# 48 extra TensorE products ahead of the output layer's step for the last three tiles of a sequence

### What does this kernel compute?

```python
h = layernorm(x)
q, k, v = h @ WQ.T, h @ WK.T, h @ WV.T
scores = (q @ k.T) / 32
masked = where(tril(scores) == 0, -inf, scores)
x = x + layernorm(softmax(masked) @ v)
n = simple_rms_norm(layernorm(x))
scale = 127 / clip(max(|n|, per row), 1e-5)
xq = clip(round(n * scale), -128, 127) / scale
x = x + layernorm(xq @ (w_int8 * weight_scale).T + bias)
```

### Which lines change?

Ahead of the first half of `dense`, for the last three tiles of each sequence, TensorE waits until bank 4 has been read for the tile before, and then multiplies 48 times a 128 x 128 identity with 512 columns of `wf` into bank 4. Each such product overwrites the one before, and the first product of `dense` overwrites the last. After them comes the wait for `qt`, as before.

```diff
+    N_IDLE = 48
     N_TAIL = 3
...
         def dense(s, i, h):
             if i == 0:
                 T.wait_ge(g_wf, EC * (s + 1))
+            if i >= NCH - 3 and h == 0:
+
+                wait_empty(T, "FF", s, i, 0)
+                for _ in range(N_IDLE):
+                    T.matmul(PS[4], ident_b, wf[:, 0:512], start=True, stop=True)
             T.wait_ge(qt_in, 16 * (s * NCH + i + 1))
             wait_empty(T, "FF", s, i, h)
             for j in range(EC):
```

### What does the profiler show before the change?

The page is one execution under the profiler, slowest core; times in us unless marked ns, Lnnn a source line. Parts: engine busy times, 40 slices in busy tenths (PEclk is TensorE's granted clock), DMA queues, the critical chain, the costliest instruction groups (busy, mean ns, idle before and its releaser), DMA issues.

```text
span 1685.7 us, 21523 instructions; the slowest of 8 cores (1674.4 to 1685.7 us)
## 1 busy us (share of the span) xinstructions
PE 1582.1 (94%) x7552; PEld 732.1 (43%) x7552; DVE 711.1 (42%) x1478; ACT 371.4 (22%) x697; POOL 143.9 (9%) x125
## 2 busy tenths in 40 slices
PE   7989999999999999999837999999999999999992
PEld 3434444444444444444313444444444444444440
DVE  4432223221135566565464222221114655656663
ACT  4432222221112112121232222231011211122111
POOL 0000000000000111110121000000010111101111
PEclk9999999999999999999978999999999999999996
DMA  8598675642442334535742655674343343434232
GB/s 235 154 263 209 168 195 165 181 141 94 122 121 68 82 96 100 111 89 160 118 131 88 191 145 152 162 183 126 91 143 81 74 110 78 115 80 108 77 77 61
DMA packets 230250, 216.90 MB, mean 129 GB/s; under 512 B 177792, under 2 KB 177792, under 8 KB 230144
## 3 DMA queue, kind: packets, MB, share of 16 engines
q1 hardware_dynamic: 220928, 181.96, 42.7%
q0 software_dynamic: 9216, 33.56, 6.4%
HBM read 130.55 MB, written 41.94 MB: 102 GB/s over the span
## 4 chain that ended last, share of the span: by engine, by line
PE 76%; DMA 9%; DVE 8%; issue 4%; ACT 2%; POOL 1%; SPq 1%; DVEq 0%; ACTq 0%; POOLq 0%
PE ps L666 6%; PE ps L667 6%; PE ps L668 6%; PE ps L684 6%; PE ps L686 6%; PE ps L685 6%; PE ps L720 6%; PE ps L650 6%; PE ps L651 6%; PE ps L652 6%; PE ps L708 4%; PE ps L706 4%; PE ps L707 4%; DMA qt<-qn 3%; DMA out<-yy 2%
## 5 line engine op out<-in xcount | busy, mean ns | idle before, releaser
L684 PE MATMUL ps<-kgh,qb 128*128 128x512 bf16 (+3 forms) x640 | 219.2, 347 | 0.0
L685 PE MATMUL ps<-kgl,qb 128*128 128x512 bf16 (+3 forms) x640 | 219.2, 347 | 0.0
L686 PE MATMUL ps<-kgh,qb 128*128 128x512 bf16 (+3 forms) x640 | 218.9, 347 | 0.0
L706 PE MATMUL ps<-vh,pt 128*128 128x512 bf16 x544 | 206.2, 379 | 0.5 <-DMA pt<-pp 0.5
L708 PE MATMUL ps<-vh,pt 128*128 128x512 bf16 x544 | 206.2, 379 | 0.0
L707 PE MATMUL ps<-vl,pt 128*128 128x512 bf16 x544 | 206.2, 379 | 0.0
L720 PE MATMUL ps<-wfb,qt 128*128 128x512 bf16 x512 | 127.1, 406 | 70.0 <-DMA qt<-qn 70.0
L666 PE MATMUL ps<-wvs,lt 128*128 128x512 bf16 x448 | 169.8, 379 | 0.3 <-DMA wvs<-wv_s 0.2
L667 PE MATMUL ps<-wvs,lt 128*128 128x512 bf16 x448 | 169.8, 379 | 0.0
L668 PE MATMUL ps<-wvs,lt 128*128 128x512 bf16 x448 | 169.8, 379 | 0.0
L957 DVE TENSOR_TENSOR kgl<-ps,kgh 128x512 bf16<-128x512 f32 x64 | 44.2, 691 | 242.8 <-ACT kgh L810 242.8
(11 more groups left out here) (116 smaller groups left out, 2035.5 us busy)
## 6 DMA issues: line engine op xcount, KB each, us to landing
wvs<-wv_s SPq DMA_DIRECT2D x128, 256.0 KB, 3.2
hs<-h_s SPq DMA_DIRECT2D x40, 512.0 KB, 3.7
xc<-x POOLq DMA_DIRECT2D x32, 512.0 KB, 4.7
qb<-q_s SPq DMA_DIRECT2D x32, 512.0 KB, 4.3
out<-yy POOLq DMA_DIRECT2D x32, 512.0 KB, 5.5
xin<-x SPq DMA_DIRECT2D x28, 512.0 KB, 5.5
q_s<-lt SPq DMA_DIRECT2D x28, 512.0 KB, 4.0
wst<-wq SPq DMA_DIRECT2D x8, 512.0 KB, 6.0
```

The lines of the kernel that those rows point to most:

```text
L684: T.matmul(ps[:, 0:w], q[:, 0, j], kgh[:, r], start=(j == 0), stop=False)
L685: T.matmul(ps[:, 0:w], q[:, 0, j], kgl[:, r], start=False, stop=False)
L686: t = T.matmul(ps[:, 0:w], q[:, 1, j], kgh[:, r], start=False, stop=(j == EC - 1 and k + 1 < len(ws)))
L706: T.matmul(ps, hi, vh[:, o], start=(b == 0), stop=False)
```

### What were the times without the change?

| what | value |
|---|---|
| time, median of 3 | 1688.01 us |
| profiled execution | 1687.31 us |
| its span on the slowest core | 1685.7 us |
| spans of the 8 cores | 1674.4 to 1685.7 us |
| TensorE (PE) busy | 1582.1 us, 94% |
| VectorE (DVE) busy | 711.1 us, 42% |
| ScalarE (ACT) busy | 371.4 us, 22% |
| granted clock of TensorE, mean of the 8 cores | 0.975 to 0.978 |
| L720 (`dense`) idle before, released by DMA qt<-qn | 70.0 us |
| chain that ended last: PE, DMA, DVE | 76%, 9%, 8% |

### What was predicted before the run?

TensorE was taken to set the pace in most of the span. 8.5 us in the first sequence plus 9.3 us in the last made 17.8 us, to 1706 us; predicted 1705.5 us, between 1696 and 1713 us.

### Did it help?

The edit cost 0.85% of the run time.

| what | before | after |
|---|---|---|
| time, median of 5 | 1688.01 us | 1698.1 us |
| ratio, with its 95% interval | | 1.0085 (1.0068 to 1.0102) |
| profiled execution | 1687.31 us | 1699.5 us |
| spans of the 8 cores | 1674.4 to 1685.7 us | 1687.8 to 1697.9 us |
| mean span of the 8 cores | 1679.2 us | 1692.2 us |

The kernel became slower by 0.85%, which on 1688 us is 14.3 us; the two medians lie 10.1 us apart, and without the longest of the five executions on each side the averages lie 10.9 us apart, so the cost is some 10 to 14 us.

The account below looks back on a forecast made before the run.

Parts of the forecast that it names:

- The price of the products: Ahead of each of the six dense steps: 48 products, one every 0.216 us, cost 10.4 us at the full clock.
- Long waits hide them: Tiles 13 and 14, first sequence: waits of 18.45 and 21.54 us cover the products, so no time is added.
- Tile 15 of the first sequence adds 8.5 us: Ahead of that dense step the wait is 1.9 us, so 8.5 us are added before a stretch bound by TensorE.
- Tile 13 of the last sequence delays VectorE too: No wait there: 10.4 us added, tile 14's block lands about 10 us later, its dense step ends 11.8 us late.
- The last tile runs at the full clock: Tile 15, last sequence: products fit its 13.97 us wait, dense step shrinks from 6.1 to 3.6 us; end 9.3 us late.
- The sum: Whole kernel: 8.5 us from the first sequence plus 9.3 us from the last give 17.8 us, to 1706 us.
- The strongest other way: Slowest core: all six fillers fall into waits, three dense steps save 1.6 to 2.5 us each, time 1682 us.

### Why was the prediction right, and where it missed?

The main cause of the slowdown is shown: 48 products of 10.4 us stand in front of dense steps whose block was already there, or nearly. Two places make it. With the products ahead of tile 13 of the last sequence alone the kernel took 1694.45 us, a ratio of 1.0059 or 9.9 us; ahead of tile 15 of the first sequence alone, 1692.81 us, a ratio of 1.0056 or 9.4 us. With all six places it was 1.0085, or 14.3 us, where 17.8 us and a time of 1705.5 us were forecast.

- **The price of the products.** Forecast 10.4 us for 48. In five of six places they took about 10.5 us from the first start to the last end, one following the next after 0.216 us. The Trainium skill (TensorE: Matmul & The Clock Gate, section Wait — 56ns, not 53.3ns?) gives a start-to-start time of N ÷ 2.4 GHz plus about 2.5 ns, 215.7 ns for 512 columns; the trace agrees. In the sixth place, ahead of tile 14 of the first sequence, they took 12.2 to 13.1 us on seven of eight cores, because they began at a granted clock of 0.50 after 3.5 to 5.9 us of idle time. The wait there, 19.6 to 21.6 us before, hid that too.
- **Long waits hide them.** Right. Ahead of tiles 13 and 14 of the first sequence, products of 512 columns and products of 32 columns gave the same ratio, 0.9975: the 10 us of extra work cost nothing. The details were less exact: after the slower products for tile 14 TensorE was idle for 3.6 to 5.1 us, where 7 us were forecast, and the dense step behind took between 3.6 and 6.4 us, depending on the core, against 5.2 to 6.5 us before.
- **Tile 15 of the first sequence adds 8.5 us.** Right: 7.7 us more between the dense steps in the kernel with the change, 8.1 us with these products alone, and the second sequence gives none of it back.
- **Tile 13 of the last sequence delays VectorE too.** Right, and the step that mattered most. There was a wait of 6.8 us right behind, ahead of tile 14, and one could expect it to swallow most of the 10.4 us. With products ahead of tile 13 alone it stayed at 6.0 us, because VectorE takes tile 13's result before it quantises tile 14, so the block comes later by as much. In the kernel with the change tile 14's dense step started 10.4 + 3.3 = 13.7 us later than before, counted from tile 12 (mean of the cores), with no wait, and took 3.62 instead of 5.2 to 5.9 us, which leaves it about 11.7 us late, where 11.8 us were forecast.
- **The last tile runs at the full clock.** Missed: forecast 3.6 us for its dense step, measured 5.30 us on seven of eight cores and 3.61 us on one, against 5.8 to 6.2 us before. The products ended 3.6 us before the block came, and at the start of the step the engine worked again at the lower of its two levels on those seven (granted clock 0.50 for 2 us of it on the slowest core). Forecast for the last sequence 9.3 us, measured 10.8 us (91.1 instead of 80.3 us from tile 12 to the end).
- **The sum.** Its terms measure 7.7 + 10.8 = 18.5 us, near the forecast 17.8. The step that failed is the equation of this sum with the change of the time: the stretches without products, or with hidden ones, were together 5.4 us shorter, and the sum had no term for them. Of the 5.4 us, 3.0 are shorter waits for the quantised block in stretches where no product was added: 2.6 instead of 4.2 us ahead of tile 12 of the first sequence, 2.5 instead of 3.9 us on the way to tile 12 of the last (means of the cores). The same waits were as short in programs that fill no long wait: with 96 narrow products at the program's start and none elsewhere they were 2.5 and 2.3 us, and the kernel took 1671.5 and 1674.2 us in two executions where that of before took 1680.4 to 1685.2 us. They stayed long with 48 products in one place, and those two kernels gained nothing. The gain does not come from the filled waits or the clock, since 96 narrow products, with TensorE idle for 12 us behind them and the clock of before, gain as much as full ones. Why it happens is not known. That it makes up the 5.4 us in the kernel with the change is inferred from the waits that shrank alike, and part of the 5.4 us may be a difference between two single executions: 3.1 us of it lie ahead of tile 12 of the first sequence, where before took 809.5 us and the kernel with the change 806.4 us, but a kernel without any added product, no quicker than that of before, took 806.2 us.
- **The strongest other way,** a time of 1682 us if all six places hid their products, did not come: TensorE went from the products to the dense step with no wait in three places of six on every core. With products only under the three long waits the kernel took 1677.37 us, a ratio of 0.9968, but narrow products in two of these places alone, which fill hardly any of the wait, already gave 0.9975.

### What carries over to other kernels?

Filling idle time of TensorE with empty products is free only where each wait is longer than the filling, so read the waits one by one, not as a sum, and look at whom the delayed result feeds: a short delay ahead of a step whose result another engine's chain needs passes to the end even past a later wait. The mean clock rose from 0.977 to 0.990 and busy time from 94% to 96% with the kernel slower, so neither is a goal. Before a gain of a quarter of a per cent is put down to what an added instruction does, run a control with the same instructions made nearly free, or moved to where they can't matter.

### What was not expected of the hardware?

- Extra TensorE instructions moved the time by 0.25 to 0.5% through stretches that they do not stand in: two times 48 products of 32 columns, 1.44 us each time, under two waits gave a ratio of 0.9975, and 96 of them in 2.72 us at the start gave 1671.5 and 1674.2 us against 1680.4 to 1685.2 us. With 48 products of 512 columns in one place no such gain was seen. Where it was, TensorE's waits for the quantised block ahead of the first sequence's tile 12 were 2.5 to 3.0 us instead of 4.1 to 4.3 us.
- With nearly the same idle time between the products and the dense step, the clock was not the same on all cores. Ahead of the last tile, after 3.6 us of idle time, 16 products took 5.30 us on seven cores and 3.61 us on the eighth; ahead of tile 13 of the first sequence, after 2.5 us, they took 5.30 us on four cores and 3.61 us on two.
